# The last attention of one batch interleaved with the first attention of the next, with one exponential per score bank

### What is the reference?

```
for each of 8 batches:
  # layer 0: 16 heads of 64, 256 queries, 256 keys; z = input (128x256), u = context
  q, k, v = Wqkv z + Winj u             # two weight sets, for columns 0-127 and 128-255
  x = layernorm(Wo softmax((q+bias) k / 8) v + bo + z)
  # layer 1: 16 heads of 16, 128 queries, 256 keys (context and x), mask
  x = x + MLP(rmsnorm(attention + x))    # gelu, 256 -> 1024 -> 256
  # layer 2: 16 heads of 16, 128 queries, 128 keys, mask, layer norms, MLP
  x = hidden + MLP(layernorm(hidden))
  # layer 3: 16 heads of 8, 256 queries, 256 keys, mask
  p = softmax(q k / sqrt(8)); mean = p v; std = sqrt(relu(p v^2 - mean^2))
  out = (instance_norm(x) * std + mean) * mask
```

### What was edited?

Steps of layer 3 of batch b and of layer 0 of batch b + 1 now alternate, in the order of the list BOTH: two steps of layer 0, then one of layer 3, one of layer 0, and so on, and two of layer 3 at the end. Each entry names the layer, the step, the maxima units put between its scores and the values' product, and those put behind them. Five units of layer 0 (transpositions included) and its first scores move in front of and into the MLP of layer 2. The first batch's layer 0 and the last batch's layer 3 run alone (FIRST, LAST3). Layer 3's exponential becomes one instruction per bank, where it was one over both. The transposed maxima of layers 0 and 3 are copied out by VectorE, no longer by ScalarE. Layer 3's output sums use the GP banks instead of PV, and layer 0's reciprocals lie in xb. The loads of the next batch's inputs, the sums behind layer 3 (end3) and its square root (std3) move later, into the next batch's layer 1. All semaphore counts come from generated sequences (MX_AT, SC_AT) in place of fixed offsets per batch.

```diff
+ENTRY = [(3, 0, 0), (3, 0, 2), (3, 0, "T"), (3, 1, 0)]
+EARLY = [(0, 0, 0), (0, 0, 2), (0, 0, "T"), (0, 1, 0)]
+BOTH = [(0, 0, [], []), (0, 1, [], []), (3, 0, [], []), (0, 2, [], [(3, 1, 2)]), (3, 1, [(3, 1, "T")], [(0, 2, 0)]),
+        (0, 3, [], [(0, 2, 2)]), (3, 2, [(0, 2, "T")], [(3, 2, 0)]), (0, 4, [], [(3, 2, 2)]),
+        (3, 3, [(3, 2, "T")], [(0, 3, 0)]), (0, 5, [], [(0, 3, 2)]), (3, 4, [(0, 3, "T")], [(3, 3, 0)]),
+        (0, 6, [], [(3, 3, 2)]), (3, 5, [(3, 3, "T")], [(0, 0, "B")]), (0, 7, [], [(0, 1, "B")]),
+        (3, 6, [], []), (3, 7, [], [])]
+FIRST = alone(0)
+FIRST[6][3].append((0, 0, "B"))
+FIRST[7][3].append((0, 1, "B"))
...
+            def mixed(b, steps, make):
+
+
+                mix = mix_of(b)
+                both = 0 <= b < B - 1
+
+                def unit(L, g, u):
+                    if u == "B":
+                        spread_out(b + 1, g)
+                    else:
+                        make[L](g, u)
+
+                for i in steps:
+                    L, k, middle, end = mix[i]
+                    if (L, k) == (3, 0):
+                        if both:
+                            unit(0, 1, "T")
+                        for name in ENTRY[:2]:
+                            unit(*name)
+                        if both:
+                            project("qp3", order_of(b), b + 1)
+                        unit(*ENTRY[2])
+                    if L == 0:
+                        scores0(b + 1, k)
+                        if k in (3, 7):
+                            denominators(b + 1, k // 2 - 1)
+                    else:
+                        scores3(b, k)
+                    for name in middle:
+                        unit(*name)
+                    if i:
+                        before, at = mix[i - 1][:2]
+                        if before == 0:
+                            pv0(b + 1, at)
+                        else:
+                            pv3(b, at)
+                        if both and (before, at) == (0, 7):
+                            denominators(b + 1, 3)
+                    if L == 0 and k == 4:
+                        denominators(b + 1, 1)
+                    if (L, k) == (3, 0):
+                        unit(*ENTRY[3])
+                    for name in end:
+                        unit(*name)
+
+            def mix_end(b):
+
+
+                if b == B - 1:
+                    pv3(b, 7)
+                    return
+                if b < 0:
+                    pv0(0, 7)
+                    denominators(0, 3)
+                for c in range(4):
+                    out_chunk(b + 1, c)
+                if b >= 0:
+                    pv3(b, 7)
+                elif B > 1:
+                    project("kp0", order_of(b + 1), b + 2)
+                for m in (2, 3):
+                    spread_out(b + 1, m)
+                for c in range(4, 8):
+                    out_chunk(b + 1, c)
+                if 0 <= b < B - 2:
+                    project("kp0", order_of(b + 1), b + 2)
...
+                make = {3: maxima_pass(b, 3, None, b3row[:], [(s_K3b, b + 1)])}
+                if not is_last(b):
+                    make[0] = maxima0(b + 1)
+                    make[0](0, 0)
                 slots_out("o2", W2O, 1)
...
+                if not is_last(b):
+                    make[0](0, 2)
                 mlp_in("n0", (s_oT, 3 * b + 3), (ld_mlp, 64 * b + 64))
+                if not is_last(b):
+                    make[0](0, "T")
                 mlp_in("n1")
                 fill("vp3")
+                if not is_last(b):
+                    make[0](1, 0)
+                    mixed(b, [0], make)
                 mlp_out("w4", 1)
+                if not is_last(b):
+                    make[0](1, 2)
 
...
+                mixed(b, range(8) if is_last(b) else range(1, 16), make)
+                mix_end(b)
...
-                    n = SC_BASE[3] + 2 * k
-                    act.wait_ge(sc_full, SC_N * b + n + 2)
-                    act.wait_ge(pv_done, SC_N * b + n - 2)
-                    act.activation(Pr[:, n % 4:n % 4 + 2, :], SCP[:], ACT.Exp, bias=bcol[:, 3 + k % 2:4 + k % 2],
-                                   scale=8.0 ** -0.5).then_inc(p_ready, 2)
...
+            def mixed(b, steps):
+                mix = mix_of(b)
+                for i in steps:
+                    L, k, middle, end = mix[i]
+                    n = SC_AT[b + (L == 0), L, 2 * k]
+                    if (L, k) == (0, 1) and b >= 0 or i == 0 and L == 3:
+                        queries3(b, [(Q3, 0), (Q3, 1)])
+                    if b < 0 and k == 0:
+                        cast(0, 0, 2)
+                    for j in range(2):
+                        act.wait_ge(sc_full, n + j + 1)
+                        pr_taken(act, n + j, 1)
+                        if L == 0:
+                            act.activation(Pr[:, (n + j) % 4, :], SC[j], ACT.Exp, scale=0.125).then_inc(p_ready, 1)
+                        else:
+                            act.activation(Pr[:, (n + j) % 4, :], SC[j], ACT.Exp, bias=bcol[:, 3 + k % 2:4 + k % 2],
+                                           scale=8.0 ** -0.5).then_inc(p_ready, 1)
+                    if (L, k) == (0, 1) and b >= 0 or i == 0 and L == 3:
+                        queries3(b, [(Q3b, 2), (Q3b, 3), (Q3, 2), (Q3, 3)])
+                    if L == 0 and k == 1:
+                        cast(b + 1, 0, 2 if b >= 0 else 3)
+                    if L == 0 and k == 2 and b >= 0:
+                        cast(b + 1, 0, 3)
+                    if L == 0 and k in (2, 4, 6):
+                        evacuate(b + 1, k // 2 - 1)
+                    if L == 3 and k == 4:
+                        sums(b, 0)
+                    if L == 3 and k == 6 and b < B - 1:
+                        evacuate(b + 1, 3)
+
+            def mix_end(b):
+                if b < 0:
+                    evacuate(0, 3)
+                else:
+                    sums(b, 1)
...
+                if not is_first(b):
+                    std3(b - 1)
...
+                if L in (0, 3):
+                    n = MX_AT[b, L, g, u]
+                    c = u if u == "T" else u // 2
+                    dst_T, dst = (nmT3, nm3) if L else (nmT0, nm0)
+                    if u == "T":
+                        dve.wait_ge(mx_full[n % 2], n // 2 + 1)
+                        dve.tensor_copy(dst_T[:, g % 2, :], MX[n % 2][:].bitcast(BF16)[:, 0:D])\
+                            .then_inc(nmT03_ready, 1)
+                        return
...
+                    if n == 1 and not is_first(b):
+                        end3(b - 1)
...
                 layer_norm(b, xa, (s_xa, 2 * b + 2), 3)
+                if not is_last(b):
+                    maxima(b + 1, 0, 0, 0)
+                    maxima(b + 1, 0, 0, 2)
...
+                else:
+                    mlp(b, o, ("n0", "n1"), "fcb", 1, lambda: maxima(b + 1, 0, 0, "T"),
+                        lambda: maxima(b + 1, 0, 1, 0))
...
+                if not is_last(b):
+                    maxima(b + 1, 0, 1, 2)
...
+            def body(b):
+
+                sp.wait_ge(s_x1, b + 1)
+                load_mlp(w2a, w2b)
                 if not is_first(b):
                     store_batch(b - 1)
-
-                sp.wait_ge(s_x1, b + 1)
-                load_mlp(w2a, w2b)
                 if not is_last(b):
                     sp.wait_ge(s_x3, b + 1)
                     load_mlp(w1a, w1b)
+                    load_inputs(b + 1)
+                    if b + 2 < B:
+                        load_z(b + 2)
```

More of the change, by code:

```diff
@@ L53 @@
 STEPS = {0: 4, 1: 2, 2: 1, 3: 4}
-SC_BASE = {0: 0, 1: 16, 2: 24, 3: 28}
-SC_N = 44
 LAG = {1: 1, 2: 1}
-PV_BASE = {0: 0, 1: 8, 2: 12, 3: 16}
-PV_N = 18
+PV_BASE = {0: 0, 1: 8, 2: 12}
+PV_N = 16
 PV0_AT = {0: 0, 1: 1, 2: 3, 3: 4}
 DEN_AT = {0: 2, 1: 5}
[L63 to L70, removed]
+UNITS1 = [(1, g, u) for g in range(NG) for u in [*range(STEPS[1]), "T"]]
+UNITS2 = [(2, 0, 0), (2, 1, 0), (2, 0, "T"), (2, 2, 0), (2, 3, 0), (2, 2, "T")]
+ALONE = {0: ([], (1, 2)), 1: ([1], (2, 0)), 2: ([], (2, 2)), 3: ([2], (3, 0)), 4: ([], (3, 2)), 5: ([3], None),
+         6: ([], None), 7: ([], None)}
+def alone(L):
+    return [(L, k, [(L, g, "T") for g in ts], [(L, *pair)] if pair else []) for k, (ts, pair) in ALONE.items()]
@@ new lines, with mix_of, sequences, units @@
+ENTRY = [(3, 0, 0), (3, 0, 2), (3, 0, "T"), (3, 1, 0)]
+EARLY = [(0, 0, 0), (0, 0, 2), (0, 0, "T"), (0, 1, 0)]
+BOTH = [(0, 0, [], []), (0, 1, [], []), (3, 0, [], []), (0, 2, [], [(3, 1, 2)]), (3, 1, [(3, 1, "T")], [(0, 2, 0)]),
[4 rows of a table added]
+FIRST = alone(0)
+FIRST[6][3].append((0, 0, "B"))
+FIRST[7][3].append((0, 1, "B"))
+LAST3 = alone(3)
+def mix_of(b):
+    return FIRST if b < 0 else LAST3 if b == B - 1 else BOTH
+def sequences():
+    mx, sc = [], []
+    def units(b, names):
+        for L, g, u in names:
+            b_of = b + 1 if L == 0 else b
```

(165 more changed lines are left out.)

426 lines of the change are left out of this document (148 added, 278 removed), and 2 rows, old and new, of the table TAKEN.

### What does the profiler show before the change?

One profiled execution on the slowest core, in us unless ns is written; L12 is line 12 of the kernel. 1 busy time (PEld: TensorE's weight loads), 2 busy tenths in 40 slices (PEclk: granted clock), 3 DMA queues, 4 the chain that ended last, 5 costly groups with the idle time before them and its releaser, 6 DMA issues. The chain is left out here.

```text
span 1368.3 us, 20220 instructions
## 1 busy us (share of the span) xinstructions
PE 1092.4 (80%) x7904; PEld 672.1 (49%) x7904; DVE 608.9 (45%) x1199; ACT 523.8 (38%) x984; POOL 230.4 (17%) x355
## 2 busy tenths in 40 slices
PE   7898768986799777997779977898678986788663
PEld 5466525564265543664346643456435565255331
DVE  1454433554345544445344453454533554345531
ACT  2433344432534335433354334533244432534232
POOL 0300004200042101320023100411004210042102
PEclk9899899998999989999899999899989998899777
DMA  9101100011100111001110101101100011100100
GB/s 381 37 1 62 62 24 26 1 66 62 40 9 5 62 61 48 1 7 60 65 45 1 66 26 51 35 1 66 62 24 25 1 66 62 40 1 5 62 0 31
DMA packets 26781, 59.94 MB, mean 44 GB/s; under 512 B 8120, under 2 KB 18752, under 8 KB 21824
## 3 DMA queue, kind: packets, MB, share of 16 engines
q1 hardware_dynamic: 26688, 58.65, 11.6%
HBM read 53.39 MB, written 5.24 MB: 43 GB/s over the span
## 5 line engine op out<-in xcount | busy, mean ns | idle before, releaser
L1250 DVE TENSOR_REDUCE nm<-MX 128x2 bf16<-128x512 f32 x256 | 165.8, 693 | 272.1 <-PE MX L540 154.3
L1553 POOL TENSOR_TENSOR Psum<-Pr 128x512 f32<-128x512 f32 x56 | 70.9, 1267 | 443.5 <-ACT Pr L1037 443.5
L1057 ACT ACTIVATE Pr<-SC,bcol 128x1024 f32<-128x1024 f32 x64 | 71.3, 1114 | 128.1 <-PE SC L731 78.7
L503 PE MATMUL GP<-zP,W 128*128 128x128 f32 x512 | 109.2, 298 | 7.0 <-DMA W<-w 7.0
L1037 ACT ACTIVATE Pr<-SC 128x512 f32<-128x512 f32 x128 | 69.5, 595 | 101.9 <-PE SC L624 101.9
L505 PE MATMUL GP<-uP,W 128*128 128x128 f32 x512 | 106.9, 293 | 0.0
L780 PE MATMUL SC<-work,K 128*128 128x512 f32 x192 | 104.3, 625 | 0.0
L1072 ACT ACTIVATE Pr<-SC,bcol 128x512 f32<-128x512 f32 x96 | 66.0, 687 | 92.0 <-PE SC L780 91.9
L503 PEld LDWEIGHTS GP<-zP,W 128*128 128x128 f32 x512 | 86.7, 209 | 10.2 <-issue 8.5
L505 PEld LDWEIGHTS GP<-uP,W 128*128 128x128 f32 x512 | 85.8, 210 | 0.0
L1261 DVE TENSOR_REDUCE nm<-MX 128x2 bf16<-128x512 f32 (+1 forms) x96 | 63.8, 687 | 39.3 <-PE MX L579 38.9
(11 more groups left out here) (184 smaller groups left out, 1904.0 us busy)
## 6 DMA issues: line engine op xcount, KB each, us to landing
WA<-w1a SPq DMA_DIRECT2D x8, 1024.0 KB, 4.8
WB<-w1b SPq DMA_DIRECT2D x8, 1024.0 KB, 6.9
WA<-w2a SPq DMA_DIRECT2D x8, 1024.0 KB, 4.8
WB<-w2b SPq DMA_DIRECT2D x8, 1024.0 KB, 6.9
W<-w SPq DMA_DIRECT2D x6, 1024.0 KB, 10.0
scratch<-U SPq DMA_DIRECT2D x16, 256.0 KB, 2.0
C<-scratch SPq DMA_DIRECT2D x96, 32.0 KB
zP<-z_in SPq DMA_DIRECT2D x8, 128.0 KB, 4.1
```

What stands on the lines that cost most here:

```text
L503: pe.matmul(dst, W0[:, piece, 2 * s, at:at + P], zP[:, s * P:s * P + P], start=True, stop=False)
L1057: act.activation(Pr[:, n % 4:n % 4 + 2, :], SCP[:], ACT.Exp, bias=bcol[:, 3 + k % 2:4 + k % 2], scale=8.0 ** -0.5).then_inc(p_ready, 2)
L1250: dve.tensor_reduce((nm3 if L else nm0)[:, g % 2, :, c:c + 1], MX[n % 2][:].rearrange("p (a k) -> p a k", a=2), AX_X, ALU.max, negate=True ...
L1553: pool.tensor_tensor(Psum[:, c % 4, :].rearrange("p (a l) -> p a l", l=D), two[:, :, 0:D], two[:, :, D:2 * D], ALU.add)\
```

### How fast was the old version?

| what | value |
|---|---|
| three runs | 1366.5 us median (1365.23 to 1368.79) |
| profiled execution | 1370.17 us, span 1368.3 us |
| PE matmul busy | 1092.4 us (80%) |
| DVE busy | 608.9 us (45%) |
| ACT busy | 523.8 us (38%) |
| POOL busy | 230.4 us (17%) |
| mean granted TensorE clock | 0.926 of full |

### Did it help?

The edit saved 10.3% of the run time.

The changed kernel takes 1225.3 us, median of four runs (1224.3 to 1229.6), against 1366.3 us before. The ratio is 0.8972 with a 95% interval of 0.8947 to 0.8997: 141 us less, where the prediction took 88 us and a range down to 1243 us.

What follows compares the result with a forecast made beforehand. TensorE was taken as the limit, stopped by the chains of layers 3 and 0. Filling 60% of 20.9 us gives 12.5 us per joint, 88 us for seven, from 1366.3 to 1279 us; range 1243 to 1322 us.

Steps and rivals of the forecast that it cites:

- What bounds the kernel: Layers 3 and 0: no engine full; TensorE, with 47.1 us of work per batch window, stops for two chains and stays the limit.
- the share: Seven merged joints: 60% of 20.9 us waiting or lost clock is gained, 12.5 us per joint, 88 us in all.
- one window of the joint: The 68 us of a batch from 655 to 723 us: TensorE busy 52.37 us, idle 15.6 us.
- the typical wait: TensorE in layers 3 and 0: waits of 1.89 and 2.49 us for the copy of a transposed maximum.
- 27 to 30 us of work: VectorE in the merged stretch: about this much work, below TensorE's 47 us.
- The prediction's way to a slower kernel: Shared-bank waits stay, 17 us of exponentials show, MLPs lengthen about 3 us each, 21 us: 1405 us; slower had chance 0.06.
- The exponential per bank: Layer 3 on ScalarE: 0.26 us more a step, 17 us over 64 steps, inside its slack, counted as nothing.

### Why the direction was right and the size wrong

**The main cause.** The gain of 141 us has four parts, and the largest isn't the interleaving that gives the change its name. Each is the difference of two measured ratios times 1366 us:

- 54 us: VectorE copies out the transposed maxima. The kernel before with this alone took 1313.1 us.
- 29 us: TensorE issues the maxima units behind the scores of their step. With this added it took 1288.9 us.
- 25 us: layer 0 starts inside the MLP. The changed kernel took 1279.4 us without early start and alternation, and 1255.1 us with the early start.
- 27 us: the steps of the two layers alternate, 1255.1 to 1225.3 us.

The 6 us left, from 1288.9 to 1279.4 us by ratio, are not clear of the measurement. The sizes hold in this order: with everything else of the change in place, giving the copies back to ScalarE costs 20 us (1248.0 us), as TensorE then has three waits for the copy in a joint, 2.2 us together, where the kernel before had six, 7.7 us together.

**What bounds the kernel was read rightly; what relieves it was not.** The prediction said that no engine is full in layers 3 and 0 and that TensorE stops for the chain of maxima, transposition, copy, scores and exponential. In the alternating steps of the changed kernel TensorE is busy for 36.33 of 38.85 us at full clock, where it was busy for 41.05 of 53.05 us at a clock of 0.93. But the alternation isn't what made it so: with the same steps in succession, and the rest of the change kept, TensorE was busy for 34.79 of 38.71 us, at full clock too.

**The step that failed is the share.** I took waits and lost clock in one window of the joint, 20.9 us, and kept 60% of it, 12.5 us, as what filling could give. The 60% came from no row. Filling gave less: the batch went from 152.89 to 149.55 us with the early start and to 145.22 us with the alternation, 7.7 us together. The terms that I left out gave more: from 163.95 us it went to 157.03 with the copies on VectorE, to 153.51 with the units behind the scores and to 152.89 with the rest, 11.1 us together. So the batch shortened by 18.7 us although the interleaving was priced too high: it brought about 52 us of the program's time where I took 88. The interleaving alone made the program faster, so the direction wasn't luck; more than half of the gain came from terms that I hadn't priced. Four things were wrong in it:

- I named the copy of a transposed maximum as the typical wait (1.89 and 2.49 us, which are the longest two of six in a joint), and read past the fact that the diff moves this very copy to another engine. I treated the interleaving as the only thing that acts on the waits. The six waits for it in one joint summed to 7.67 us, and the timeline of ScalarE showed them behind casts and moments that nobody needed yet. The copy on VectorE shortens them to 2.87 us, and TensorE's busy time falls by 2.7 us with it as its clock rises from 0.92 to 0.96: 7.5 us a joint before any step is moved.
- I didn't price that the new lists issue the maxima units behind the scores of their step. With the copies already on VectorE this alone took 3.0 us off the joint (75.85 to 72.82), 2.4 of them by an earlier first exponential of layer 3.
- I expected the other layer's step to shorten the waits between the steps. Fourteen steps took 38.71 us in succession and 38.85 us alternating, with 1.5 us more of TensorE's work beside them.
- The window ended at 723 us, where layer 0's last product does. The tail behind it, with the last quotients and the output projection, shrank as well: from the last exponential of the joint to the cast of layer 1's keys it is 18.46 us before and 14.26 us after, since layer 0's last product and part of its quotients now run beside the last two steps of layer 3. These 4.2 us were outside the sum, and the alternation shows its gain only there: without it this stretch took 18.83 us.

A smaller slip: the sum gave VectorE 27 to 30 us of work in the window, where the four rows add up to 26.2; nothing hung on it.

**The moved units did not hurt as feared.** The prediction's way to a slower kernel had them lengthen each MLP by about 3 us. The part of the batch with the MLP grew by 2.1 us and took 4.1 us of TensorE's work in (68.55 to 72.63 us busy); in the changed kernel with the old order of the layers it had grown by 0.6 us without them. Moved out of it, to the place in front of layer 3's start, the same units and first step cost 65 us (1292.8 us): their waits of 2.06, 1.56 and 0.48 us then stand in the open, in a stretch with a granted clock of 0.79.

**The exponential per bank was rightly counted as nothing.** With one exponential over both banks put back the kernel took 1225.8 us. The first bank coming free earlier gave nothing either: with the steps alternating, TensorE has a product and a maxima unit to issue before it needs the bank.

**In TensorE's own timeline** the alternating steps look like this (start, duration, instruction, idle before):

```profile
614.13 0.27 PE L659 MATMUL MX<-identb,nm 128*128 128x128 bf16 x2 [0.48 <-DVE nm L1358]
614.34 1.08 PE L706 MATMUL PV<-Pr,V 128*64 128x256 f32 x8
615.35 0.39 PE L624 MATMUL MX<-b3row,sel 64*128 64x512 bf16 x2
615.58 0.38 PE L630 MATMUL MX<-K3b,Q3b 64*128 64x256 bf16 x4
615.80 0.38 PE L683 MATMUL SC<-nmT,sel 64*128 64x512 bf16 x2
616.01 1.03 PE L689 MATMUL SC<-Q,K 64*128 64x256 f32 x8
616.97 0.64 PE L792 MATMUL GP<-Pr,V 128*32 128x256 f32 x8
...
620.16 0.27 PE L659 MATMUL MX<-identb,nm 128*128 128x128 bf16 x2 [0.50 <-DVE nm L1358]
```

The product of layer 0 (L706) stands between a transposition and the next maxima unit, which waits for no copy here. The same holds without the alternation, with a product of layer 3 in this place. What is left is a wait of 0.3 to 0.9 us for the reduction ahead of each transposition.

### What carries over to other kernels?

When TensorE waits for a small copy, look in the timeline of the copying engine at what stands ahead of it: if it is work that nobody waits for yet, try another engine or another place in the queue before hiding the wait. Here the other engine was worth 54 us and the alternation 27. When a diff moves such an instruction to another engine in passing, price that by itself, from the waits it ends. In a hand-ordered queue issue what the next consumer needs (here the scores) ahead of what only later steps need, and give the uncovered start of a chain to a stretch that has waits of its own. When two chains are interleaved, measure whether the steps themselves pass faster, or only what stands at their end.

### What did the runs show of the hardware?

An engine takes its instructions in the order in which they stand, ready or not: a copy of 0.37 us began 1.38 us after the transposition it copies had ended, and another 1.96 us after, behind casts and moments for which TensorE wasn't waiting. The Trainium skill, "Trainium Architecture — The Big Picture", in the section "Inside one NeuronCore", says that each engine has its own instruction stream and that the engines meet only at semaphores; the trace agrees, since on VectorE, with none of these casts ahead of it, the copy ended TensorE's wait after 0.47 us.

Some waits cost twice. Of the 18.7 us that a batch lost, 5.5 us are a shorter busy time of the same 989 matmuls, at a mean granted clock of 0.98 where it was 0.95. In the kernel before, the scores behind idle times of 1.46 and 1.30 us at the start of layer 3 took 1.95 and 1.87 us, and those behind 2.49 us at the start of layer 0 took 1.95 us; most of the same groups later in the layers took 1.02 to 1.04 us. Not every wait did this: the first scores of layer 0 stood behind another 1.46 us and took 1.04 us. In the stretch where steps alternate the granted clock is 1.00, the higher of the two levels; in the start of layer 3 it was 0.76 before and is 0.82 after, the average of stretches at 1.2 and at 2.4 GHz.
